# Register loads of TensorE, and who makes the one-hot matrices, in two passes of a graph network

**Profile.** How to read it: one execution, slowest core, us unless ns; L and a number is a source line. 1 busy time by engine, 2 the same in 40 slices (tenths; PEclk the granted TensorE clock), 3 DMA queues, 4 the chain that set the end, 5 groups by cost and what they waited for, 6 DMA issues and landing times. The chain is left out here.

```text
span 7912.9 us, 99497 instructions
## 1 busy us (share of the span) xinstructions
PE 4076.1 (52%) x24003; PEld 3550.8 (45%) x24004; DVE 3750.5 (47%) x8553; ACT 965.3 (12%) x2035; POOL 4735.0 (60%) x4987
## 2 busy tenths in 40 slices
PE   1045936656586777566666433334333335555554
PEld 0033725555575776366666333333333333554553
DVE  8999766666696555543333222222222222332333
ACT  2000002222202333111111000000000001111111
POOL 4777767777600000277777577775777773776772
PEclk6555556666697889666666766667666665777776
DMA  3200013333471110222322323224223222223222
GB/s 84 65 2 2 2 21 106 107 109 106 97 239 49 3 3 2 91 52 52 51 52 51 103 52 50 53 52 101 52 53 51 52 52 43 59 59 51 59 59 26
DMA packets 571348, 469.59 MB, mean 59 GB/s; under 512 B 454787, under 2 KB 471257, under 8 KB 571287
## 3 DMA queue, kind: packets, MB, share of 16 engines
q0 software_dynamic: 158192, 275.72, 16.3%
q1 hardware_dynamic: 404167, 140.32, 7.4%
q10 hardware_dynamic: 8928, 52.83, 1.7%
HBM read 351.86 MB, written 116.52 MB: 59 GB/s over the span
## 5 line engine op out<-in xcount | busy, mean ns | idle before, releaser
L1854 POOL DMA_INDIRECT Y_rows<-scratch_Y,rows x2496 | 2372.6, 951 | 2003.3 <-DMA scratch_Y<-Y_window 1232.7
L1975 PE MATMUL acc<-onehot,Y_rows 128*128 128x128 f32 x3328 | 678.4, 395 | 930.8 <-DMA Y_rows<-scratch_Y,rows 930.8
L1975 PEld LDWEIGHTS acc<-onehot,Y_rows 128*128 128x128 f32 x3328 | 652.8, 304 | 949.2 <-issue 949.2
L2077 POOL DMA_INDIRECT T_rows<-scratch_T,rows x832 | 791.3, 951 | 354.6 <-issue 267.4
L1907 DVE TENSOR_SCALAR onehot<-col,loc,edge_weight 128x128 f32<-128x128 f32 x2496 | 668.0, 366 | 640.3 <-PE acc L1975 640.1
L1256 POOL DMA_INDIRECT Q_rows<-scratch_Q,rows x806 | 764.5, 948 | 267.4 <-issue 223.5
L857 POOL DMA_INDIRECT scratch_rec<-scatter_recs,scatter_rows x782 | 772.3, 988 | 250.4 <-issue 231.4
L1408 PE MATMUL psum_h<-PN,onehotT 128*128 x1612 | 519.2, 463 | 410.9 <-ACT attr_termsT L1363 212.3
L1975 PE MATMUL acc<-Y_rows,onehot 128*128 128x128 f32 x1664 | 337.8, 393 | 720.4 <-DMA Y_rows<-scratch_Y,rows 720.4
L1975 PEld LDWEIGHTS acc<-Y_rows,onehot 128*128 128x128 f32 x1664 | 325.0, 303 | 733.3 <-issue 733.3
L1408 PEld LDWEIGHTS psum_h<-PN,onehotT 128*128 128x128 f32 x1612 | 421.4, 320 | 474.3 <-issue 437.8
(11 more groups left out here) (416 smaller groups left out, 6748.7 us busy)
## 6 DMA issues: line engine op xcount, KB each, us to landing
scratch_c<-c_gamma ACTq DMA_DIRECT2D x62, 832.0 KB
c_in<-scratch_c SPq DMA_DIRECT2D x62, 832.0 KB, 4.4
Y_rows<-scratch_Y,rows POOLq DMA_INDIRECT x2496
scratch_Y<-Y_window SPq DMA_DIRECT2D x75, 512.0 KB, 2.6
slots<-scratch_rec SPq DMA_DIRECT2D x1638, 2.0 KB
T_rows<-scratch_T,rows POOLq DMA_INDIRECT x832
attr<-scratch_rec SPq DMA_DIRECT2D x832, 8.0 KB
Q_rows<-scratch_Q,rows POOLq DMA_INDIRECT x806
```

The lines of the kernel that those rows point to most:

```text
L1854: nc.gpsimd.indirect_dma_start(rows[:, h, u, :], None, table, bass.IndirectOffsetOnAxis(ap=idx[:, h, u:u + 1], axis=0))\
L1975: added = nc.tensor.matmul(ps[:, ds(win[u], P)], stay, move, start=False, stop=True, skip_group_check=True)
L2077: nc.gpsimd.indirect_dma_start(rows[:, h, u, :], None, table, bass.IndirectOffsetOnAxis(ap=idx[:, h, u:u + 1], axis=0))\
```

**Old kernel.**

| | us |
|---|---|
| time, median of 3 runs (lowest to highest) | 7909.38 (7902.74 to 7918.78) |
| the profiled execution: its own time / its span | 7914.59 / 7912.9 |
| layer 0's second pass (2191 to 2423): length / TensorE busy / VectorE busy / ScalarE busy | 232 / 197.49 / 224.04 / 11.04 |
| granted TensorE clock there, busy share of the DMA engines | 0.99, 0.70 |
| its transfers of `c_in` (832 KB each), issue to landing | 4.4 |
| layer 1's loop (2508 to 3175): length / TensorE busy / VectorE busy / ScalarE busy | 667 / 490.25 / 396.05 / 211.71 |
| granted TensorE clock there, busy share of the DMA engines | 0.91, 0.09 |

**Reference program.**

```python
def _L0_gnn_ref(x, edge_index, edge_attr, W1, b1, gamma, beta, W2, b2):
    row, col = edge_index[0], edge_index[1]
    h = jnp.concatenate([x[row], x[col], edge_attr], axis=-1) @ W1 + b1
    h = relu((h - mean(h)) * rsqrt(var(h) + eps) * gamma + beta)
    msgs = h @ W2 + b2
    sums = jax.ops.segment_sum(msgs, row, num_segments=n_nodes)
    return sums / (counts + 1.0)[:, None] + x

def _L1_gnn_ref(x, edge_index, W, b, gamma, beta):   # with a loop edge per node
    norm = dinv[src] * dinv[dst]
    h = x @ W.T
    agg = jax.ops.segment_sum(h[src] * norm[:, None], dst, num_segments=N) + b
    r = relu(agg)
    return (r - mean(r)) * rsqrt(var(r) + eps) * gamma + beta

x = layernorm(x + L0(x, ...)); x = layernorm(x + L1(x, ...)); ...
```

**Modification.** In layer 1 the two rows of `pairs` are interleaved by batch in one partition, and one register load brings the 32 offsets of a batch in place of two loads of 16. `pair_loc` is kept in bf16 and compared with the bf16 copy of `col`. In layer 0's second pass one load brings the offsets of two batches (32 registers with the padding, which GpSimd now sets to zero at the start), and of the 13 one-hots of a batch VectorE makes 9; ScalarE makes 4 as relu(1 - |local node - column|), with four small activations and one over all four, ahead of its work on `pair_locs`.

```diff
--- before.py
+++ after.py
@@ -140,6 +140,8 @@
     "attr_turned": "a batch's attributes transposed, in PSUM",
     "attr_back": "and in SBUF",
     "onehot_made": "one-hot matrices of a group or batch",
+    "distance_made": "distances of a tile's local nodes from the columns, by scalar",
+    "rest_made": "one-hot matrices of a batch's last tiles, by scalar",
     "onehot_turned": "transposed, in PSUM",
     "onehot_back": "and in SBUF",
     "h_made": "products of a group's tiles in PSUM",
@@ -569,6 +571,7 @@
                            allow_small_or_imprecise_dtypes=True).then_inc(S["iota_made"].sem, 1)
             nc.gpsimd.iota(K["tile_no"][:, :], [[1, BODY]], base=0, channel_multiplier=BODY,
                            allow_small_or_imprecise_dtypes=True).then_inc(S["iota_made"].sem, 1)
+            nc.gpsimd.memset(K["tab0"][:, :], 0)
             nc.gpsimd.memset(K["X"][:, NW - 1:NWP, :], 0.0).then_inc(zeroed.sem, 1)
             nc.gpsimd.memset(K["w1c_wide32"][:, :, :], 0.0).then_inc(zeroed.sem, 1)
 
@@ -1176,12 +1179,22 @@
     return [eng.snap(r, donate=True, min_val=0, max_val=top) for r in regs]
 
 
-def pair_offsets(eng, pairs, row, b):
+def body_offsets(eng, tab, row, i, top):
 
     Memory.made += 1
-    regs = [eng.alloc_register(name=f"pair_{Memory.made}_{u}") for u in range(BB)]
-    eng.load(regs, pairs[row:row + 1, ds(b * BB, BB)])
-    return [eng.snap(r, donate=True, min_val=0, max_val=(NW - 1) * P) for r in regs]
+    regs = [eng.alloc_register(name=f"tile_{Memory.made}_{u}") for u in range(2 * BP)]
+    eng.load(regs, tab[row:row + 1, ds(i * (2 * BP), 2 * BP)])
+    values = [eng.snap(r, donate=True, min_val=0, max_val=top) for r in regs]
+    return values[0:B], values[BP:BP + B]
+
+
+def pair_offsets(eng, pairs, i):
+
+    Memory.made += 1
+    regs = [eng.alloc_register(name=f"pair_{Memory.made}_{u}") for u in range(2 * BB)]
+    eng.load(regs, pairs[0:1, ds(i * (2 * BB), 2 * BB)])
+    values = [eng.snap(r, donate=True, min_val=0, max_val=(NW - 1) * P) for r in regs]
+    return values[0:BB], values[BB:2 * BB]
 
 
 def clear_acc(nc, K, psum):
@@ -1426,6 +1439,7 @@
 
 
 HALF_OUT = 3 * 512
+BY_VECTOR = 9
 
 
 def stage_edge_sum(nc, S, top, d, K):
@@ -1435,6 +1449,7 @@
         c = m.sb("c_in", [P, 2, B, F])
         msg = m.sb("messages", [P, 2, B, F])
         oh = m.sb("onehot", [P, 2, B, P])
+        far = m.sb("distance", [P, 2, B - BY_VECTOR, P])
         tiles = m.sb("pair_tiles", [P, PC, P, REC0])
         acc = m.ps("acc", [P, 4096])
         block = m.block()
@@ -1452,9 +1467,10 @@
         @block.vector
         def _(v):
             def onehot(b, h):
+                shape = [P, BY_VECTOR, P]
                 need(v, S["summed"], b - 1)
-                nc.vector.tensor_tensor(oh[:, h, :, :], K["col"][:, 0:P].unsqueeze(1).to_broadcast([P, B, P]),
-                                        K["loc0"][:, ds(b * B, B)].unsqueeze(2).to_broadcast([P, B, P]),
+                nc.vector.tensor_tensor(oh[:, h, 0:BY_VECTOR, :], K["col"][:, 0:P].unsqueeze(1).to_broadcast(shape),
+                                        K["loc0"][:, ds(b * B, BY_VECTOR)].unsqueeze(2).to_broadcast(shape),
                                         ALU.is_equal).then_inc(S["onehot_made"].sem, 1)
 
             def batch(b, h, i):
@@ -1478,6 +1494,16 @@
 
         @block.scalar
         def _(act):
+            def batch(b, h, i):
+
+                for u in range(BY_VECTOR, B):
+                    nc.scalar.activation(far[:, h, u - BY_VECTOR, :], K["col"][:, 0:P], ACT.Abs, scale=-1.0,
+                                         bias=K["loc0"][:, ds(b * B + u, 1)]).then_inc(S["distance_made"].sem, 1)
+                need(act, S["distance_made"], (B - BY_VECTOR) * (b + 1))
+                need(act, S["summed"], b - 1)
+                nc.scalar.activation(oh[:, h, BY_VECTOR:B, :], far[:, h, :, :], ACT.Relu, scale=-1.0, bias=K["ones"][:, 0:1])\
+                    .then_inc(S["rest_made"].sem, 1)
+            batches(act, bodies, batch)
             act.wait_ge(S["tiles_in"].sem, 16 * PC)
             for k in range(2):
                 for j in range(PC):
@@ -1490,9 +1516,15 @@
         def _(pe):
             clear_acc(nc, K, acc)
 
+            wins = None
+
             def batch(b, h, i):
-                win = offsets(pe, K["tab0"], 1, b, (NW - 1) * P)
+                nonlocal wins
+                if h == 0:
+                    wins = body_offsets(pe, K["tab0"], 1, i, (NW - 1) * P)
+                win = wins[h]
                 need(pe, S["onehot_made"], b + 1)
+                need(pe, S["rest_made"], b + 1)
                 need(pe, S["messages_made"], b + 1)
                 for u in range(B):
                     last = nc.tensor.matmul(acc[:, ds(win[u], P)], msg[:, h, u, :], oh[:, h, u, :], start=False,
@@ -1531,8 +1563,11 @@
             sp.dma_start(b2[:, :], d["L0_gnn_b2"].rearrange("(o f) -> o f", o=1).to_broadcast([P, F]))\
                 .then_inc(S["weights_in"].sem, 16)
             sp.dma_start(shift[:, :], d["L0_gnn_beta"].rearrange("(f o) -> f o", o=1)).then_inc(S["weights_in"].sem, 16)
-            sp.dma_start(K["pairs"][:, :], d["pairs"]).then_inc(S["pairs_in"].sem, 16)
-            sp.wait_ge(S["pairs_in"].sem, 16)
+            by_batch = K["pairs"][:, :].rearrange("o (b r t) -> o b r t", r=2, t=BB)
+            for r in range(2):
+                sp.dma_start(by_batch[:, :, r, :], d["pairs"][r:r + 1, :].rearrange("o (b t) -> o b t", t=BB))\
+                    .then_inc(S["pairs_in"].sem, 16)
+            sp.wait_ge(S["pairs_in"].sem, 32)
 
         @block.scalar
         def _(act):
@@ -1624,7 +1659,7 @@
             def onehots(b, h, size):
                 for to, k in ((ohs, 0), (ohd, 1)):
                     shape = [P, size, P]
-                    nc.vector.tensor_tensor(to[:, h, 0:size, :], K["col"][:, 0:P].unsqueeze(1).to_broadcast(shape),
+                    nc.vector.tensor_tensor(to[:, h, 0:size, :], K["col_b"][:, 0:P].unsqueeze(1).to_broadcast(shape),
                                             K["pair_loc"][:, ds(k * PAIRS + b * BB, size)].unsqueeze(2).to_broadcast(shape),
                                             ALU.is_equal).then_inc(S["onehot_made"].sem, 1)
 
@@ -1663,7 +1698,7 @@
                 last.then_inc(S["blocks_made"].sem, 1)
 
             def batch(b, h, i):
-                src, dst = (pair_offsets(pe, pairs, r, b) for r in range(2))
+                src, dst = pair_offsets(pe, pairs, b)
                 for g in range(groups):
                     need(pe, S["blocks_back"], groups * b + g + 1)
                     if g < groups - 1:
@@ -2324,7 +2359,7 @@
         K["slots1"], K["weight"] = top.sb("slots1", [P, T1, REC0]), top.sb("edge_weight", [P, T1])
         with Memory(nc) as gcn:
             K["H"] = gcn.sb("H", [P, NWP, F])
-            K["pair_loc"], K["pairs"] = gcn.sb("pair_loc", [P, 2 * PAIRS]), gcn.sb("pairs", [2, PAIRS], I32)
+            K["pair_loc"], K["pairs"] = gcn.sb("pair_loc", [P, 2 * PAIRS], BF16), gcn.sb("pairs", [1, 2 * PAIRS], I32)
             with Memory(nc) as sums:
                 K["pair_locs"] = sums.sb("pair_locs", [P, 2, PC, P])
                 K["STf"] = K["ST"] = sums.sb("ST", [P, NWP * P])
```

**Estimate beforehand.** The prediction took TensorE to set layer 1's loop and VectorE layer 0's second pass, with TensorE close behind. It summed 7909 - 97 (layer 1's loads) - 18 (layer 0's pass) + 6 (ScalarE's late work) = 7800 us, range 7778 to 7838.

**Effect.** Change in run time: -0.63%.

| | before | changed |
|---|---|---|
| time, median (lowest to highest), us | 7905.48 (7891.85 to 7918.78), 5 runs | 7853.39 (7852.16 to 7860.45), 5 runs |
| ratio to before, 95% interval | | 0.9937 (0.9922 to 0.9951) |
| profiled span, us | 7912.9 | 7851.7 |
| layer 0's second pass, first to last matmul, us | 2193.6 to 2419.3: 225.7 | 2193.4 to 2418.6: 225.2 |
| layer 1's loop, first to last adjacency matmul, us | 2508.6 to 3171.8: 663.2 | 2510.2 to 3110.9: 600.7 |

The change is 52 us (0.6%) faster; 109 were forecast, with 7800 us in a range of 7778 to 7838. The gain lies in layer 1's loop: it is 62.5 us shorter in the profile of the changed kernel, and the whole span 61.2 us. The profiled execution before took 7914.6 us, 9 more than the median, so the profiles differ by more than the medians do. Layer 0's second pass is as long as it was.

The account below looks back on a forecast made before the run.

Parts of the forecast that it names:

- I take the same for one of 32: Layer 1's loop: a 32-register load costs about 1.1 us like one of 16, so 88 batches save 97 us.
- bf16 can only shorten one-hots that nobody waits for: Layer 1's loop: bf16 operands can only shorten VectorE's one-hots, for which waits are 1.4 us in all.
- SyncE's transfers are a floor near 3060.9 us: Layer 1's loop: SyncE issues 832 transfers until 3060.9 us regardless of TensorE, so at most some 107 us can go.
- minus 18: Layer 0's second pass: fewer VectorE one-hots save 0.3 us a batch over 62 batches, 18 us, with TensorE close behind.
- plus 6: Layer 0's second pass: ScalarE's pairs' tile activations come behind its one-hots, delaying its copy of the sums, about 6 us back.
- The other side: Slower case, 7925 us: a 32-register load costing two of 16, and ScalarE bounding layer 0's pass; chance of slower 0.03.
- Its second condition: Layer 0's second pass: four small activations with a wait make ScalarE the bound at over 3.9 us a batch.

**Why the prediction was wrong in size and right in sign.**

**The main cause.** The one register load of 32 that layer 1 now makes for a batch takes 2.13 us; the two loads of 16 that it replaces took 1.10 each, and 2.37 from the start of the first to the end of the second. So the gap ahead of each of the 88 batches shrank by 0.24 us and not by 1.1. With that load as the only change the kernel took 7845.1 us against 7901.6; with the bf16 local nodes as the only change 7903.7. The whole gain comes from this load: some 22 us by shorter gaps and some 40 by a higher clock of TensorE behind them, 62 between two profiles of which the first is 9 us above its median (the medians of the whole kernel differ by 52).

**The term that was mis-sized: "I take the same for one of 32".** The forecast said that a load costs 1.1 us whatever its size, since 13 registers took 1.11 us and 16 took 1.10, and booked 97 us for one load a batch less. The shorter gaps gave 22. Loads of 4 to 32 registers were then measured at 0.33 to 2.13 us, 0.064 us a register. 13 costs as much as 16, as if its size were rounded up to a multiple of four; two points this close couldn't show a slope. The fixed part that merging can save is small.

**What was left out and paid back: the clock.** At full clock a batch of layer 1 took 7.18 and 6.82 us by turns, and takes 6.93 and 6.57 with one load: 0.25 us x 88 = 22 us. The loop went from 663.2 to 600.7 us, so some 40 of its 62 us are something else. Before, 36 of the 88 batches ran in part at 1.2 GHz (eight passes in 2.02 us instead of 1.11) and took 7.9 to 8.5 us, and the granted clock of the loop was 0.91; with one load the idle stretches are up to 2.0 us, 5 batches are of this kind and the clock is 0.99. Half of the 36 began slow right behind an idle stretch of about 2.25 us, while others behind a stretch as long didn't. In the other half the slow matmuls came later in the batch, and the idle stretch behind it shrank to 1.5 us where 1.9 is usual; that is why the idle time as a whole fell by 14 us and not by 22. With loads that made every second idle stretch 7.9 us long, the clock fell to 0.79. Four programs with two loads took 655 to 665 us in this loop, three with one load 600 to 603, with bf16 operands or without; so the part of the clock is 30 to 43 us, by which of them are compared. The forecast kept the clock as it was and didn't speak of it. The Trainium skill, in "TensorE: Matmul & The Clock Gate" under "HAM oscillation — how this bites in real kernels", tells of such a pattern with waits for transfers, where TensorE begins each piece of work cold. The trace with idle stretches of 7.9 us agrees, there behind the sequencer's own loads: 2.02 against 1.11 us behind each of them. With the 2.25 us of the kernel before it was so behind some stretches only.

**"bf16 can only shorten one-hots that nobody waits for": right, and it shortened none.** They took 2.29 us each for 2048 columns before and after. The Trainium skill, in "VectorE: DVE Perf Modes" under "What auto-detection actually checks", gives the faster mode of a two-tensor operation only where every tensor is 16-bit with a step of one, and for the plain mode, under "Side-by-side: where the cycles go for N=2048 bf16", about 2293 ns. Here the local nodes are read with a step of zero, and the median of 2293 ns agrees with the plain mode; no run here varies the step.

**"SyncE's transfers are a floor near 3060.9 us": not reached.** They were all issued by 3062.7 us, as forecast; the loop's matmuls ended near 3112 us.

**Layer 0's pass: minus 18 and plus 6 were forecast, and it stayed at 225 us.** The forecast rightly saw that VectorE set the pace and TensorE was close behind, but took the merged load for 1.1 us here too, half of it to a batch. With ScalarE's four one-hots alone, and one load of 13 a batch, the pass took 215.3 us, 11 less (18 had been forecast, and the other 7 aren't explained), and the kernel 7888.4 us against 7901.6. With the 32-register load for two batches as well the pass took 225.2 us, and with no load at all 209.7. So VectorE's relief was real, and the load gave it back: the long load starts some 1.5 us before the matmuls ahead of it end, takes 2.13, and leaves TensorE idle for about 1.1 us ahead of every second batch, 37.9 us in the pass, against 19.8 with a load of 13 ahead of each. ScalarE's late work on the pairs' tiles cost some 2 us at the end of the pass (the last copy of the sums ended at 2423.3 us instead of 2421.5), not 6.

**The other side.** The forecast's way to a slower kernel was a load of 32 that costs as much as two of 16. That condition came nearly true (2.13 against 2.21 us) and the kernel was still faster, by the 22 us that two loads in a row cost on top and the 40 of the clock. Its second condition, ScalarE as the bound of layer 0's pass, didn't come true: ScalarE itself waited 108 us for TensorE there. Why idle stretches of up to 2.0 us nearly always leave the clock up and those of 2.25 us often don't is shown here only as these rows, not explained.

**What to carry to other kernels.**

Measure what a register load costs at two sizes far apart before merging loads: here the cost lies in the registers and hardly in the load. In layer 1, where both loads stood in the same gap, one of 32 beat two of 16 by 0.24 us. In layer 0 a load of 13 ahead of each batch beat one of 32 ahead of every second, with 20 us of idle time of TensorE in place of 38. The one load in layer 1 together with ScalarE's one-hots and the loads of 13 in layer 0 was not measured. Where TensorE stands idle in every round of a loop, look at the matmuls behind the gap: if they take twice their usual time, a small cut of the gap can give back more than its own length. And a wait that a profile puts down to one engine may hide another that ends at about the same time; a run that leaves one of them out tells which holds.

**What was not expected of the hardware.**

- A register load from SBUF on TensorE's queue took 0.33 us for 4 registers, 1.10 for 16 and 2.13 for 32. Loads of 17 and 14 that began one and 18 words into the row took 4.05 and 3.34 us, four times as much a register.
- 0.24 us less idleness a batch, in gaps of 1.9 and 2.25 us by turns, moved TensorE's granted clock in the loop from 0.91 to 0.99 and was worth nearly twice as much by the clock as by itself.
